# Two attentions written out image by image, and one block for router and experts, in a two-layer early-fusion kernel

**Profiler page.** One profiled execution on the slowest core, in us unless ns is written; L12 is line 12 of the kernel. 1 busy time (PEld: TensorE's weight loads), 2 busy tenths in 40 slices (PEclk: granted clock), 3 DMA queues, 4 the chain that ended last, 5 costly groups with the idle time before them and its releaser, 6 DMA issues. The chain is left out here.

```text
span 2594.1 us, 25683 instructions
## 1 busy us (share of the span) xinstructions
PE 1444.2 (56%) x7802; PEld 1170.7 (45%) x7802; DVE 1933.5 (75%) x2125; ACT 1536.7 (59%) x2685; POOL 1049.9 (40%) x970
## 2 busy tenths in 40 slices
PE   6898111155255255255245254354678899479994
PEld 4665000144244144244234243243677677368883
DVE  4674799999999999999999999999941476311111
ACT  1232666687787777777777777787852333134341
POOL 1100455655656656656556556656630000110002
PEclk7755555566566576576576566576655655689997
DMA  3000500011011011011011011011111000246662
GB/s 97 1 0 18 168 0 0 0 28 37 10 28 45 1 28 46 0 34 40 0 37 37 0 37 37 1 37 37 37 53 31 1 0 1 112 169 253 244 254 84
DMA packets 51118, 132.40 MB, mean 51 GB/s; under 512 B 8743, under 2 KB 31117, under 8 KB 46670
## 3 DMA queue, kind: packets, MB, share of 16 engines
q1 hardware_dynamic: 38814, 120.49, 14.2%
q0 software_dynamic: 3296, 6.69, 0.7%
q10 hardware_dynamic: 8912, 4.09, 0.6%
HBM read 115.18 MB, written 16.07 MB: 51 GB/s over the span
## 5 line engine op out<-in xcount | busy, mean ns | idle before, releaser
L1013 POOL TENSOR_TENSOR moe_less_by<-moe_pairs 128x384 f32<-128x384 f32 (+11 forms) x648 | 800.7, 1236 | 859.0 <-DVE moe_pairs L1405 667.9
L1398 DVE COPY_PREDICATED moe_pairs<-moe_swap,moe_pairs 128x768 f32<-128x768 int32 (+9 forms) x666 | 821.1, 1236 | 47.8 <-ACT moe_swap L1320 45.8
L1405 DVE COPY_PREDICATED moe_pairs<-moe_swap,moe_held 128x768 f32<-128x768 int32 (+14 forms) x666 | 788.8, 1187 | 22.3
L1318 ACT ACTIVATE moe_held<-moe_pairs 128x768 f32<-128x768 f32 (+16 forms) x648 | 641.9, 991 | 212.8 <-DVE moe_pairs L1405 208.8
L1320 ACT ACTIVATE moe_swap<-moe_less_by 128x384 f32<-128x384 f32 (+11 forms) x648 | 377.9, 583 | 153.0 <-POOL moe_less_by L1013 147.8
L1041 PE MATMUL moe_gate_ps<-early_gate_e,normed 97*128 97x384 f32 (+1 forms) x272 | 192.6, 862 | 453.3 <-ACT moe_picked_t L1231 317.1
L1041 PEld LDWEIGHTS moe_gate_ps<-early_gate_e,normed 97*128 97x128 f32 (+1 forms) x272 | 78.5, 317 | 515.5 <-issue 369.4
L1095 PE MATMUL moe_total_ps<-moe_product,moe_expert_w 96*96 96x128 f32 (+1 forms) x1152 | 181.1, 327 | 71.1 <-POOL moe_product L985 71.1
L1078 PEld LDWEIGHTS moe_mlp_ps<-moe_picked_t,moe_expert_w 96*96 96x96 f32 x1088 | 201.7, 242 | 39.7 <-issue 39.4
L1078 PE MATMUL moe_mlp_ps<-moe_picked_t,moe_expert_w 96*96 96x128 f32 (+1 forms) x1088 | 208.9, 362 | 2.2 <-ACT moe_picked_t L1231 2.2
L1095 PEld LDWEIGHTS moe_total_ps<-moe_product,moe_expert_w 96*96 96x96 f32 x1152 | 172.9, 212 | 73.1 <-POOL moe_product L985 73.1
(11 more groups left out here) (228 smaller groups left out, 2144.0 us busy)
## 6 DMA issues: line engine op xcount, KB each, us to landing
ex_w<-in_ex_w SPq DMA_DIRECT2D x34, 1764.5 KB, 10.0
moe_expert_w<-in_expert_w SPq DMA_DIRECT2D x72, 576.0 KB, 4.3
x_slots<-zeros SPq DMA_DIRECT2D x1, 4992.0 KB, 17.3
y_slots<-zeros SPq DMA_DIRECT2D x1, 4992.0 KB, 33.3
ex_x<-x_slots POOLq DMA_DIRECT2D x34, 96.0 KB, 6.7
y_slots<-ex_y ACTq DMA_DIRECT2D x34, 96.0 KB, 10.0
patches<-in_patches SPq DMA_DIRECT2D x2, 864.0 KB, 9.0
out<-ex_h_rows SPq DMA_DIRECT2D x2, 384.0 KB, 3.1
```

The costliest lines, as they stand in the source:

```text
L1013: nc.gpsimd.tensor_tensor(less_by[g][:, 0:columns(t, stage)[0]], high[:, 0], low[:, 0], ALU.subtract).then_inc(compared, 1)
L1318: nc.scalar.activation(held[g][:, :, 0:moved], low, ACT.Copy).then_inc(marked, 1)
L1398: last = nc.vector.copy_predicated(part_of(low, ks), mask, part_of(high, ks))
L1405: last = nc.vector.copy_predicated(part_of(high_live, ks), mask, part_of(held[g][:, :, 0:moved], ks))
```

**Starting point.**

| what | value |
|---|---|
| time, median of 3 (lowest to highest) | 2594.26 us (2590.88 to 2596.79) |
| time of the profiled execution | 2595.81 us |
| span of its profile | 2594.1 us |
| TensorE matmul, busy | 1444.2 us (56%) |
| VectorE, busy | 1933.5 us (75%) |
| ScalarE, busy | 1536.7 us (59%) |
| GpSimd, busy | 1049.9 us (40%) |
| mean granted TensorE clock | 0.654 |
| loop of a0, about | 100 to 225 us from the start |
| loop of a1, about | 2040 to 2195 us |
| routed experts and the end | 2280 to 2594 us |

**Reference program.**

```python
# layer 0, attention (12 heads of 16)
att = jnp.where(causal, q @ k.T * D ** (-0.5), -jnp.inf)
y = softmax(att) @ v
return y @ Wproj
...
# layer 1, attention (16 heads of 12)
attn_score = softmax(q @ k.T * scale)
attn = (1.0 - g) * attn_score + g * pos_score[None]
attn = attn / jnp.sum(attn, axis=-1, keepdims=True)
y = attn @ v
return y @ w_proj.T + b_proj
...
# layer 1, experts: top 2 of 32
h = gelu(x @ W1 + b1); h = gelu(h @ W2 + b2); z = h @ W3 + b3; out = z @ Wl + bl
y = (sel * topk_w[:, :, None]).sum(axis=1)
```

**Change tried.**

- v is held with 32 columns for each head (the 20 or 16 spare ones are zero), and the product takes v as the stationary operand and the transposed probabilities (68 columns) as the moving one. Four heads land at partitions 0, 32, 64 and 96 of one result, so y comes out transposed and is not transposed on TensorE.
- Normalization moves from y on VectorE to the probabilities, on GpSimd. In a1 GpSimd also scales the positional table and adds it (three operations of 68x1088); the positional product ahead of the loop goes.
- Keys are spread by head on ScalarE, for four images at a time.
- Scores are made two images ahead in a0 and three in a1, in a ring of four banks; the loops are written out.
- The output is projected after every four images, over groups of four heads with 128 rows.
- Router, experts and gathering are one block. The positional table is kept untransposed.

```diff
-    QK = 4 * D if rope else 2 * D
+    ROWS = 32
+    QUADS = heads // 4
+    RING = 4
+    LEAD = 2 if rope else 3
+    HOLD = LEAD + 1
...
+                nc.gpsimd.memset(v_all[:, :, :], 0.0).then_inc(cleared, 1)
...
+                for j in range(BATCH):
+                    pool.wait_ge(inverted if rope else part, j + 1)
+                    last = nc.gpsimd.tensor_tensor(probs[j % HOLD][:, :, :], probs[j % HOLD][:, :, :],
+                                                   spread(stat[j % HOLD][:, 2, :].unsqueeze(2), full), ALU.mult)
+                    if gated:
+                        last.then_inc(shared, 1)
+                        if j:
+                            pool.wait_ge(normalized, j)
+                        nc.gpsimd.tensor_tensor(pos_part[:, :, :], pos[:, :, :],
+                                                spread(stat[j % HOLD][:, 3, :].unsqueeze(2), full),
+                                                ALU.mult).then_inc(pos_scaled, 1)
+                        pool.wait_ge(shared, j + 1)
+                        pool.wait_ge(pos_scaled, j + 1)
+                        last = nc.gpsimd.tensor_tensor(probs[j % HOLD][:, :, :], probs[j % HOLD][:, :, :], pos_part[:, :, :],
+                                                       ALU.add)
+                    last.then_inc(normalized, 1)
...
-                    for h in range(heads):
-                        last = nc.tensor.matmul(y_ps[0:S, h * hd:(h + 1) * hd], probs_t[u][:, h, :],
-                                                v_b[u][:, h * hd:(h + 1) * hd], start=True, stop=True)
+                    for h in range(*spans[n]):
+                        q, row = h // 4, h % 4 * ROWS
+                        last = nc.tensor.matmul(y_ps[row:row + ROWS, q * S:(q + 1) * S],
+                                                v_all[:, j, h * ROWS:(h + 1) * ROWS], probs_t[j % 2][:, h, :],
+                                                start=(h < 4), stop=(h >= heads - 4))
...
+                def out(q, m):
+                    pe.wait_ge(y_taken, QB * (q + 1))
+                    if q or m:
+                        pe.wait_ge(out_added, 2 * q + m)
+                    for c in range(QUADS):
+                        last = nc.tensor.matmul(out_ps[0:H2, 0:QB * S], w_proj[:, c, m * H2:(m + 1) * H2],
+                                                y_all[:, c, q % 2 * QB * S:(q % 2 + 1) * QB * S], start=(c == 0),
+                                                stop=(c == QUADS - 1))
...
+                for j in range(LEAD):
+                    for n in range(BANKS):
+                        score(j, n)
+                for i in range(BATCH):
+                    if i + LEAD < BATCH:
+                        score(i + LEAD, 0)
+                        if rope:
+                            score(i + LEAD, 1)
+                    pe.wait_ge(normalized, i + 1)
+                    turn(i, 0)
+                    turn(i, 1)
+                    if gated and i + LEAD < BATCH:
+                        score(i + LEAD, 1)
+                    weigh(i, 0)
+                    if gated:
+                        turn(i, 2)
+                        if i + LEAD < BATCH:
+                            score(i + LEAD, 2)
+                    for n in range(1, BANKS):
+                        weigh(i, n)
...
+                    for x in range(first, end):
+                        m, h = divmod(x, HH)
+                        last = nc.scalar.activation(k_heads[n % 2][:, m, h, :],
+                                                    qk_all[:, 2 + m, n * QB * S:(n + 1) * QB * S],
+                                                    ACT.Copy, scale=head_mask[:, h:h + 1])
...
-                for n, (h0, h1) in enumerate(spans):
-                    act.wait_ge(pos_turned, n + 1)
-                    nc.scalar.activation(pos_t[:, h0:h1, :],
```

More of the change, by code:

```diff
@@ L196, in tokens_phase @@
     table = keep["tables"]
-    pos_t, pos_sum, ungate, pe_t, m1_w, m1_b = (
-        table[k] for k in ("pos_t", "pos_sum", "ungate", "pe_t", "m1_w", "m1_b"))
+    pos, pos_sum, ungate, pe_t, m1_w, m1_b = (
+        table[k] for k in ("pos", "pos_sum", "ungate", "pe_t", "m1_w", "m1_b"))
     heads = 16
-    spans = [(n, min(heads, n + 6)) for n in range(0, heads, 6)]
     full = [S, heads, S]
@@ L482, in attention_phase @@
         v_all = sb(f"{name}_v_all", [S, BATCH, VD])
[L483 to L489, removed]
+        rot = [sb(f"{name}_rot{u}", [H2, QB * S]) for u in range(2)] if rope else []
@@ L501, in attention_phase @@
             nc, ctx, name, "projected cosined sined projections_taken v_made v_taken")
-        pos_made, pos_taken, gates_scaled = semaphores(nc, ctx, name, "pos_made pos_taken gates_scaled")
+        gates_scaled, = semaphores(nc, ctx, name, "gates_scaled")
         out_made, out_added = semaphores(nc, ctx, name, "out_made out_added")
[L504 to L517, removed]
@@ L519, in there, with bank, by_head, _ @@
-        def there(b):
-            return not isinstance(b, int) or 0 <= b < BATCH
+        def bank(j, n):
+            return s_ps[(j * BANKS + n) % RING]
+        def by_head(n, ap):
+            h0, h1 = spans[n]
+            return ap[0:S, 0:(h1 - h0) * S].rearrange("p (h s) -> p h s", s=S)
         with nc.Block() as block:
-            if rope:
-                @block.gpsimd
-                def _(pool):
+            @block.gpsimd
+            def _(pool):
+                nc.gpsimd.memset(v_all[:, :, :], 0.0).then_inc(cleared, 1)
+                if rope:
@@ L598, in step, with score @@
[L598 to L601, removed]
+                def score(j, n):
+                    use = j * BANKS + n
+                    pe.wait_ge(keyed, j // QB + 1)
+                    if use >= RING:
+                        pe.wait_ge(scores_taken, use - RING + 1)
+                    for m, a, e, at, place in segments:
+                        if at == n:
+                            last = nc.tensor.matmul(
+                                bank(j, n)[0:S, place * S:(place + e - a) * S], qk_all[:, m, j * S:(j + 1) * S],
+                                k_heads[j // QB % 2][:, m, a:e, j % QB * S:(j % QB + 1) * S], start=True, stop=True)
+                    last.then_inc(scored, 1)
@@ new lines, in turn, with weigh @@
+                def turn(j, n):
+                    use = j * BANKS + n
+                    if use >= 2:
+                        pe.wait_ge(unturned, use - 1)
+                    for h in range(*spans[n]):
+                        last = nc.tensor.transpose(t_ps[use % 2][0:S, (h - spans[n][0]) * S:(h - spans[n][0] + 1) * S],
+                                                   probs[j % HOLD][:, h, :], ident[0:S, 0:S])
+                    last.then_inc(turned, 1)
+                def weigh(j, n):
+                    if n == 0:
+                        if j:
+                            pe.wait_ge(y_taken, j)
+                    pe.wait_ge(unturned, j * BANKS + n + 1)
+                    for h in range(*spans[n]):
+                        q, row = h // 4, h % 4 * ROWS
+                        last = nc.tensor.matmul(y_ps[row:row + ROWS, q * S:(q + 1) * S],
+                                                v_all[:, j, h * ROWS:(h + 1) * ROWS], probs_t[j % 2][:, h, :],
+                                                start=(h < 4), stop=(h >= heads - 4))
+                    if n == BANKS - 1:
+                        last.then_inc(weighed, 1)
@@ new lines, in out @@
+                def out(q, m):
[6 more added lines that the diff above has]
+                                                stop=(c == QUADS - 1))
+                    last.then_inc(out_made, 1)
@@ L607, in _ @@
                 pe.wait_ge(v_taken, NV)
[L608 to L617, removed]
@@ L632, in _ @@
+                for m in range(2):
+                    out(NB - 1, m)
             @block.scalar
             def _(act):
[L634 to L643 removed]
@@ L671, in step @@
[L671 to L675, removed]
-                nc.scalar.sem_inc(stored, START)
+                        nc.scalar.activation(
+                            v_all[:, 2 * k:2 * k + 2, :].rearrange("p b (h e) -> p b h e", e=ROWS)[:, :, :, 0:hd],
+                            banks[4 + k % 2][0:S, 0:2 * D].rearrange("p (b h e) -> p b h e", b=2, e=hd),
+                            ACT.Copy).then_inc(v_taken, 1)
@@ new lines, in keys @@
+                def keys(n, first, end):
+                    if first == 0:
+                        act.wait_ge(projections_taken, 4 * n + 4)
+                        if n >= 2:
+                            act.wait_ge(scored, (n - 1) * QB * BANKS)
+                    for x in range(first, end):
[3 more added lines that the diff above has]
+                                                    ACT.Copy, scale=head_mask[:, h:h + 1])
+                    if end == heads:
+                        last.then_inc(keyed, 1)
@@ L683, in _ @@
```

(142 more changed lines are left out.)

496 lines of the change are left out of this document (168 added, 328 removed).

**After the run.** New time over old: 0.9723, so faster.

The changed kernel takes 2522.44 us (median of four runs, 2521.97 to 2522.88) against 2594.59 us before: a ratio of 0.9723, 95% interval 0.9706 to 0.9740, or 72 us less. Both new loops have a granted clock between half and full. These windows of the changed kernel hold the loops of a0 and a1; the columns are those of the earlier trace rows.

A forecast was written before the change was run, and what follows sets the result against it. TensorE at half clock bounded both old loops; at mostly full clock, VectorE and ScalarE would bound a0, GpSimd's passes a1. Terms: 2594 - 43 (a0) - 24 (a1) - 6 (block and tokens) = 2521 us, range 2478 to 2575.

The forecast's parts named there:

- TensorE's work would not shrink: Both loops: TensorE's work stays, with the new product at 2.9 us an image of a0 at half clock, like the scores.
- mostly the full clock: Both loops: fuller TensorE work, from 68-column products and scores made ahead, brings mostly full clock, from 0.50 and 0.51.
- The way by which it was to end slower: Clock stays at half: 8.8 and 11.7 us an image bound a0 and a1, about 2629 us; chance of slower 0.10.
- 43 us saved: a0: 5.5 us an image, 88 us plus 12 to fill and drain, against 143 with the last projection.
- VectorE's round: a0 at full clock: VectorE's passes and small operations, with ScalarE's round, bound an image at 5.5 us.
- four passes of 1.0 us each: a0: VectorE makes four passes of 1.0 us an image, and small ones.
- 24 us saved: a1: 8.3 us an image, 133 us plus 20 to fill and drain, against 176; 24 us saved.
- the positional product that goes: Ahead of a1's loop: removing it saves some 8 us, but keys on ScalarE take most back.
- The named bound: a1: GpSimd's three passes of 1088 elements, 2.6 us each, 7.9 with waits; taken as 8.3 us an image.
- One block for router and experts: Router and experts: one block spares two boundaries, about 5 us.
- The tokens stage: Tokens stage: saves 1 us.

**Why the prediction was right in its number and wrong in its main step.**

The forecast was 2521 us, between 2478 and 2575; measured were 2522.44. Most of the way to it was another one, and that the number fits so closely is luck.

**The main cause is the form of the product with v.** The forecast said that TensorE's work would not shrink: a product that moves 68 columns twice for each head costs what the scores cost, 2.9 us an image of a0 at half clock, 1.4 at full. This is the step that failed. In the changed kernel the product takes 1.20 us at half clock and 0.74 at full. Four heads have 32 stationary columns each and write to partitions 0, 32, 64 and 96, and their matmuls overlap: with all heads at one place the same 24 matmuls take 2.90 and 1.58 us, about what the forecast gave them, and the kernel takes 2560.67 us in place of 2522.44. So with the product at the forecast's price the kernel ends 40 us above the forecast, though inside its range. Before the change TensorE was busy 94 and 95% of the two loops, so its work set the time of an image. Putting the new product alone into the old kernel brought 2593.69 down to 2541.11 us, 76% of the gain, with the granted clock still at 0.50 and 0.51.

The Trainium skill has this rule: "TensorEngine Tiling (Array Packing)", Overview, Theoretical Speedup, gives up to 4 times for a dimension of at most 32, and "TensorE: Matmul & The Clock Gate", Part 3, tells of matmuls at different tile positions that run at once, 2.38 times as fast for three column positions with 512 columns moving. The traces here agree in kind, with 2.1 times at full clock for four positions and 68 columns in float32.

**The clock was over-weighted.** The forecast put the gain down to mostly the full clock. Measured were 0.74 in the loop of a0 and 0.65 in that of a1, from 0.50 and 0.51 before. What the clock gives in a0 can be read from steps of the changed kernel without the projection: 5.54 us in the half-clock stretch from 114 to 134 us and 4.70 at full clock, 0.84 us apart. Over all 15 steps that would be 13 us of the stage's 41.7, an estimate from these two steps, and on the high side, as not all of the loop ran at full clock. The way by which it was to end slower, 2629 us with the clock at half, had the same error in it: the kernel with the new product alone stayed at half clock and gained 53 us.

**a0.** The forecast was 5.5 us an image, bound by VectorE at full clock, and 43 us saved; measured 5.37 and 41.7. The average hides two limits. At half clock TensorE still bounds the loop, busy 19.80 of 20 us, at 5.54 us an image; with the product at one place it would be 7.25 there, as measured. At full clock VectorE bounds it, busy 9.84 of 10 us, at 4.70. The forecast had VectorE's round too long and the clock too high, and the two nearly cancelled. Its four passes of 1.0 us each were backed by one of them only, the difference at 1.00; in the changed kernel the mask takes 2 x 0.57, the maximum 0.94, the sum 0.99 and the difference, beside GpSimd's pass, 1.56. The new product alone saves 22.5 of the 41.7 us. The other 19 need scores that lie ready: when the scores wait again for the difference of the image ahead, the stage takes 186.2 us in place of 159.8 and VectorE waits 39.1 us for them in place of 14.7. At half clock on both sides that wait costs 1.8 us an image (7.33 against 5.54), so it is the wait and not the clock that makes most of the difference.

**a1.** The forecast was 8.3 us an image and 24 us saved, 8 of them from the positional product that goes, taken back by keys on ScalarE; measured 7.62 and 30.5. The named bound, GpSimd with three passes of 2.6 us, was right in kind in the changed kernel: nine of fifteen steps take 7.60 to 7.62 us, which is its three passes, 2.00, 2.00 and 2.48, and 1.01 us of waiting for small VectorE operations that these passes hold up. It was mis-sized, 7.9 with waits. It is also worth little to lift: with all passes cut to one head an image still takes 7.51 us, since TensorE at half clock is then busy 20.00 of 20 us at 7.20 an image, and more with the projection. Nor did the rewriting of a1 beyond the product bring anything: with the product alone its stage takes 195.2 us at 7.57 an image, with VectorE busy 113.65 of 125 us; with everything it takes 199.4 at 7.62. Moving normalization to GpSimd takes work from VectorE and makes an image's chain longer, and the third image of scores only pays that back: with two ahead the kernel takes 2594.76 us, an image of a1 12.43. Whether two would do with the next exponentials ahead of the copies on ScalarE, as in a0, no run tells.

**The rest.** One block for router and experts was put at 5 us, with nothing in the profile behind it, and gave 2.2. Even that is not shown to be the block's: the same stretch, its code untouched, went from 365.1 to 368.3 us when only the product was changed. The tokens stage was to save 1 and lost 0.8, as it waits for its input. The terms were thus 43, 24, 5 and 1, and came out 41.7, 30.5, 2.2 and -0.8.

**What to carry to other kernels.**

When a loop is bound by TensorE and its matmuls have few columns on the output side, swap the operands so that the narrow one is stationary in 32 columns, and send four of them to partitions 0, 32, 64 and 96: count such a group by its overlap and not by its moving columns. When work moves to a slower engine within a chain, count the chain of one image against the number of images in flight; one image too few, in the order in which the engines take them, can cost all that the rest has gained. When two limits lie close together, removing one alone says little about which of them set the pace; the length of single steps in the trace does. And a total that comes out right says little about its terms: try the cheapest single part of a change by itself.

**What the runs showed of the hardware.**

- Four float32 matmuls of 68 rows by 32 columns with 68 columns moving, at four column positions, overlap: 24 in 0.74 us against 1.58 at one position at full clock, and in 1.20 against 2.90 at half. In the kernel before with the new product alone they took 0.91 at half clock; why less than 1.20 is open.
- In these traces VectorE's operations on two SBUF operands waited for a GpSimd pass to end, even a small one: a product of 16 elements a partition took 1.15 us beside a GpSimd pass and 0.17 without. In this timeline of VectorE in a1 that product ends at 2066.46, and GpSimd's pass at 2063.94 + 2.48 = 2066.42. In a0 the difference over 816 elements starts at 180.04 us, beside a pass from 179.23 to 180.78, and ends at 181.63: 1.59 us, where it takes 1.00 without a pass.

```profile
2065.02 0.25 DVE L735 RECIPROCAL a_st<-a_st 68x16 f32<-68x16 f32 x1
2065.31 1.15 DVE L736 TENSOR_TENSOR a_st<-a_st,ungate 68x16 f32<-68x16 f32 x1
2066.49 0.17 DVE L737 TENSOR_TENSOR a_st<-a_st 68x16 f32<-68x16 f32 x1
```

```profile
2063.94 2.48 POOL L529 TENSOR_TENSOR a_p<-a_p,early_a_wqk 68x1088 f32<-68x1088 f32 x1
```

- Operations with one operand in PSUM were not held up: in a1 the difference over 408 elements, from PSUM and SBUF, runs beside GpSimd's passes (from 2068.72 us) and took 0.574 us with the full passes and with the short ones. The Trainium skill, "GPSIMD Engine Reference", section 1, Specifications, names contention with VectorE instructions that have two SBUF inputs; the trace agrees, with 1.56 against 1.00 us on average for the difference over 816 elements.
- A GpSimd pass over 1088 elements takes 2.00 us where one operand is a spread column and 2.48 where both are full.
